# Linear attention on one core: tokens on partitions, kv times Wo multiplied once per batch and head, chunk output kept in PSUM

## The edit

The attention stage is written anew. In a slot the tokens of one 128-token tile lie on the partitions, and the four heads of a group lie along the row (4 x 128). The normaliser is a product with the spread key sums on GpSimd and a row sum on VectorE. The scaled queries are transposed on TensorE and multiplied with `mo`, which is kv times Wo of a head, multiplied once per batch and head and kept split; in every second chunk it is read back from memory. The output of a token tile stays in its PSUM bank over all 16 heads and is copied out once per chunk. Split Wq, split kv times Wo and the split turned inputs are stored in memory and loaded again. The bias of the queries is one more matmul. The order in which the normalisation and routing steps of earlier chunks stand in the queues changes too, and the loops over chunks and key tiles are now written out. The expert and shared stages are as before.

```diff
...
+            def load_wq(n, single):
+                g, b, sem_at = n % G, 2 if single else 0, in_wqs if single else in_wqd[n % 2]
+                at = wq_at(n, b)
+                sp.wait_ge(st_wq[g], 16 * KC)
+                if n - 2 < G:
+                    sp.wait_ge(st_wq[n - 2], 16 * KC)
+                if single:
+                    if n - 1 < G:
+                        sp.wait_ge(st_wq[n - 1], 16 * KC)
+                    sp.wait_ge(t_wqs, n)
+                else:
+                    sp.wait_ge(t_q, TPC * (n - 1))
+                sp.dma_start(wq[:, at:at + 2, :, :].rearrange("p b a n -> p b (a n)").bitcast(F32),
+                             wq_store[g, :, b:b + 2, :]).then_inc(sem_at, 16)
...
-            def sqn_low(n, j):
-                k = n * HPG + j
-                pool.wait_ge(a_sqh, k + 1)
-                pool.wait_ge(t_o, k)
-                pool.tensor_tensor(sqn_l[:, :], sqn[:, :], sqn_h[:, :].bitcast(F32),
-                                   ALU.subtract).then_inc(p_sql, 1)
+            def products(s):
+                b = s // (2 * G * TPC)
+                pool.wait_ge(d_sq, s + 1)
+                pool.wait_ge(a_ks, b + 1)
+                g = s // TPC % G
+                pool.tensor_tensor(tokens(q_exp[:, :]), tokens(sq[:, s % 2, :]),
+                                   ksum[:, b % 2, g * D:(g + 1) * D].rearrange("p (a d) -> p a d", a=1).to_broadcast(
+                                       [P, HPG, D]), ALU.mult).then_inc(p_prod, 1)
...
-            def norms(n, j):
-
-                k = n * HPG + j
-                dve.wait_ge(t_n, k + 1)
-                dve.wait_ge(t_b, k)
-                dve.tensor_scalar(rn[:, :], n_ps[:, 0:TPC], NORM_EPS, None, ALU.add).then_inc(d_rn, 1)
-                dve.wait_ge(d_rn, 2 * k + 1)
-                dve.reciprocal(rn[:, :], rn[:, :]).then_inc(d_rn, 1)
-
-            def normal(n, j):
-                k = n * HPG + j
-                dve.wait_ge(t_b, k + 1)
-                dve.wait_ge(p_sql, k)
-                dve.tensor_tensor(sqn[:, :], n_ps[:, :], sq[:, j % 2, :], ALU.mult).then_inc(d_sqn, 1)
...
+            def wq_low(i):
+                at = wq_at(i // KC, i % KC)
+                pool.wait_ge(a_wq, i + 1)
+                pool.tensor_tensor(wq[:, at, 1, :], raw[:, 2 + i % 2, :], wq[:, at, 0, :].bitcast(F32),
+                                   ALU.subtract).then_inc(p_wq, 1)
...
+            def normal(s):
+                dve.wait_ge(p_prod, s + 1)
+                dve.wait_ge(d_sqn, s)
+                dve.tensor_reduce(norm[:, :], tokens(q_exp[:, :]), AX.X, ALU.add).then_inc(d_rn, 1)
+                dve.wait_ge(d_rn, 3 * s + 1)
+                dve.tensor_scalar(norm[:, :], norm[:, :], NORM_EPS, None, ALU.add).then_inc(d_rn, 1)
+                dve.wait_ge(d_rn, 3 * s + 2)
+                dve.reciprocal(rn[:, :], norm[:, :]).then_inc(d_rn, 1)
+                dve.wait_ge(d_rn, 3 * s + 3)
+                dve.tensor_tensor(tokens(sq[:, s % 2, :]), tokens(sq[:, s % 2, :]),
+                                  rn[:, :].rearrange("p (j a) -> p j a", a=1).to_broadcast([P, HPG, D]),
+                                  ALU.mult).then_inc(d_sqn, 1)
+
+            def queries_low(s):
+                dve.wait_ge(a_th, s + 1)
+                dve.tensor_tensor(st[:, s % 2, 1, :], tr_ps[:, :], st[:, s % 2, 0, :].bitcast(F32),
+                                  ALU.subtract).then_inc(d_tl, 1)
...
+            def slot(c, g, t):
+                n, m = c * G + g, key_tile(c, g)
+                s, e1, e2 = TPC * n + t, post(c, 1), post(c, 2)
+                if m is not None and t == 0:
                     normed(m)
+                    scaled(m)
+                if m is not None and t == 2:
+                    keys(m)
+                    sum_keys(m)
+                if m is not None and t == 3:
+                    values_low(m, ka_ps)
+                if e1 is not None:
+                    if (g, t) == (0, 0):
+                        statistics(e1, (0, 1), stats1, d_stat1, d_y)
+                    if (g, t) == (0, 2):
+                        statistics(e1, (2, 3), stats1, d_stat1, d_y)
+                        aggregate(e1, stats1, mv1, d_stat1)
+                    if (g, t) == (0, 3):
+                        normal_output(e1)
+                    if (g, t) == (1, 0):
+                        residual(e1, (0, 1))
+                        statistics(e1, (0, 1), stats2, d_stat2, d_norm)
+                    if (g, t) == (1, 1):
+                        residual(e1, (2, 3))
+                        statistics(e1, (2, 3), stats2, d_stat2, d_norm)
+                        aggregate(e1, stats2, mv2, d_stat2)
+                    if (g, t) == (1, 2):
+                        normal_residual(e1)
+                    if g == 3 and t >= 1:
+                        choose(e1, t - 1)
+                if e2 is not None and (g, t) == (0, 1):
+                    slots_and_weights(e2)
+                if live(s):
+                    queries(s)
+                if e2 is not None and (g, t) == (0, 0):
+                    count_earlier(e2)
+                if t == 0 and makes(n):
+                    state_low(n, 0, ka_ps)
+                if t == 1 and makes(n):
+                    state_low(n, 2, kb_ps)
+                if m is not None and t == 3:
+                    state(m)
+                if live(s):
+                    normal(s)
+                if t == 0 and makes(n):
+                    state_low(n, 1, kb_ps)
+                if t == 1 and makes(n):
+                    state_low(n, 3, ka_ps)
+                if live(s - 1):
+                    queries_low(s - 1)
+                if m is not None and t == 0:
                     turned_low(m)
+                if t == 3 and makes(n + 1):
+                    group_state(n + 1)
...
+            def make(n, j, ps):
+                k = made(n) * HPG + j
+                pe.wait_ge(p_wo, k + 1)
+                pe.wait_ge(d_kvg, 2 * made(n) + 2)
+                three(pe, ps[:, :], (kv_h[:, :], kv_l[:, :]), (wo[:, k % 2, 0, :], wo[:, k % 2, 1, :])).then_inc(t_m, 1)
+
+            def query(s):
+                n, t = s // TPC, s % TPC
+                c, g = n // G, n % G
+                pe.wait_ge(a_q, 2 * s)
+                if g == 0:
+                    pe.wait_ge(in_xq[t], 16 * (c + 1))
+                if s == 0:
+                    pe.wait_ge(a_k, 2 * TPB)
+                if t == 0 and n >= G:
+                    pe.wait_ge(in_wqd[n % 2], 16 * ((n - G) // 2 + 1))
+                pe.matmul(q_ps[:, :], pick[:, g, :], brow[:, :], start=True, stop=False, skip_group_check=True)
+                order = (2, 3, 0, 1) if t == TPC - 1 else (0, 1, 2, 3)
+                for i, b in enumerate(order):
+                    at = wq_at(n, b)
+                    if t == 0 and n < G:
+                        pe.wait_ge(p_wq, KC * n + b + 1)
+                    if t == 0 and n >= G and b == 2:
+                        pe.wait_ge(in_wqs, 16 * (n - G + 1))
+                    last = three(pe, q_ps[:, :], (xq[:, t, 0, b, :], xq[:, t, 1, b, :]),
+                                 (wq[:, at, 0, :], wq[:, at, 1, :]), first=False, last=i == KC - 1)
+                    if t == TPC - 1 and i == 1:
+                        last.then_inc(t_wqs, 1)
+                last.then_inc(t_q, 1)
+
+            def turn_query(s):
+                pe.wait_ge(d_sqn, s + 1)
+                pe.wait_ge(d_tl, s)
+                for j in range(HPG):
+                    at = slice(j * D, (j + 1) * D)
+                    last = pe.transpose(tr_ps[:, at], sq[:, s % 2, at], ident[:, :])
+                last.then_inc(t_tr, 1)
+
+            def output(s):
+                n, t = s // TPC, s % TPC
+                c, g = n // G, n % G
+                pe.wait_ge(d_tl, s + 1)
+                if g == 0 and c > 0:
+                    pe.wait_ge(a_ev, TPC * (c - 1) + t + 1)
+                if t == 0 and makes(n):
+                    pe.wait_ge(d_ml, made(n) * HPG + HPG)
+                if t == 0 and not makes(n):
+                    pe.wait_ge(in_md[n % 2], 16 * (2 * (n // (2 * G)) + g // 2 + 1))
+                for i, j in enumerate((3, 0, 1, 2) if t == TPC - 1 else (0, 1, 2, 3)):
+                    at, w = slice(j * D, (j + 1) * D), m_at(n, j)
+                    if t == 0 and not makes(n) and j == 3:
+                        pe.wait_ge(in_ms, 16 * (n // (2 * G) * G + g + 1))
+                    last = three(pe, out_ps[t][:, :], (st[:, s % 2, 0, at], st[:, s % 2, 1, at]),
+                                 (mo[:, w, 0, :], mo[:, w, 1, :]), first=g == 0 and i == 0,
+                                 last=g == G - 1 and i == HPG - 1)
+                    if t == TPC - 1 and i == 0:
+                        last.then_inc(t_ms, 1)
+                last.then_inc(t_out, 1)
...
-            def norm(n, j):
-                k = n * HPG + j
```

(237 more changed lines are left out.)

943 lines of the change are left out of this document (440 added, 503 removed).

## The program it belongs to

```python
q = hidden_states @ Wq.T + bq           # k, v the same, with 4 heads
sq, sk = elu(q) + 1, elu(k) + 1
kv = einsum('bhsd,bhse->bhde', sk, v)
qkv = einsum('bhsd,bhde->bhse', sq, kv)
norm = einsum('bhsd,bhd->bhs', sq, sk.sum(axis=2))
attn = qkv / (norm[..., None] + EPS)
return attn.transpose(0, 2, 1, 3).reshape(b, s, H * D) @ Wo.T
# layer: x = x + layernorm(attention(layernorm(x)))
#        x = x + layernorm(top-4-of-32 experts + shared(layernorm(x)))
```

## Where the time went without the edit

| | |
|---|---|
| time of the kernel, median of 3 | 2114.03 us |
| span of the profiled execution | 2115.5 us |
| TensorE matmul, busy | 1932.1 us (91%) |
| TensorE weight load, busy (overlaps) | 1600.8 us (76%) |
| VectorE, busy | 1275.6 us (60%) |
| GpSimd, busy | 1042.5 us (49%) |
| ScalarE, busy | 859.9 us (41%) |
| HBM read and written | 192.63 and 92.27 MB |

### Profiler output for the unedited kernel

The page is one execution under the profiler, slowest core; times in us unless marked ns, Lnnn a source line. Parts: engine busy times, 40 slices in busy tenths (PEclk is TensorE's granted clock), DMA queues, the critical chain, the costliest instruction groups (busy, mean ns, idle before and its releaser), DMA issues. The chain is left out here.

```text
span 2115.5 us, 32814 instructions
## 1 busy us (share of the span) xinstructions
PE 1932.1 (91%) x9808; PEld 1600.8 (76%) x9808; DVE 1275.6 (60%) x2457; ACT 859.9 (41%) x1460; POOL 1042.5 (49%) x825
## 2 busy tenths in 40 slices
PE   6999999999999999999999999982599969999996
PEld 5788888887887878778788777762499958888875
DVE  4345447466566547736655736745478855666666
ACT  3344444443444434434444333320355544333331
POOL 1144544347446534634744745734677753444443
PEclk9999999999999999999999999985799989999998
DMA  2044522223222322222222232211599971232222
GB/s 87 30 155 164 191 75 85 79 67 117 78 69 79 98 66 67 95 72 68 76 75 84 77 101 70 93 55 53 193 324 318 319 261 60 90 90 73 78 63 80
DMA packets 128900, 231.29 MB, mean 109 GB/s; under 512 B 26118, under 2 KB 29062, under 8 KB 128520
## 3 DMA queue, kind: packets, MB, share of 16 engines
q1 hardware_dynamic: 99592, 201.06, 29.0%
q10 hardware_dynamic: 8704, 16.78, 2.1%
q0 software_dynamic: 20480, 11.94, 2.0%
HBM read 192.63 MB, written 92.27 MB: 135 GB/s over the span
## 5 line engine op out<-in xcount | busy, mean ns | idle before, releaser
L381 POOL TENSOR_TENSOR a_sqn_l<-a_sqn,a_sqn_h 128x512 fp32r<-128x512 f32 x128 | 164.9, 1288 | 464.6 <-ACT a_sqn_h L503 460.9
L71 PE MATMUL a_out_ps<-a_wo_h,a_o_h 128*128 128x512 f32 x512 | 222.0, 434 | 2.0 <-DVE a_o_l L685 2.0
L71 PE MATMUL a_q_ps<-a_xT_h,a_wq_h 128*128 (+1 forms) x512 | 211.3, 413 | 6.7 <-issue 5.2
L72 PE MATMUL a_out_ps<-a_wo_l,a_o_h 128*128 128x512 f32 x512 | 210.3, 411 | 0.0
L73 PE MATMUL a_out_ps<-a_wo_h,a_o_l 128*128 128x512 f32 x512 | 210.0, 410 | 0.0
L1524 POOL DMA_INDIRECT s_got<-expert_rows,s_slot x128 | 148.4, 1160 | 116.3 <-DVE s_slot L1683 59.4
L367 POOL TENSOR_TENSOR a_wq_l<-a_wq_raw,a_wq_h 128x512 fp32r<-128x512 f32 x129 | 166.9, 1294 | 78.4 <-ACT a_wq_h L483 78.2
L72 PE MATMUL a_q_ps<-a_xT_l,a_wq_h 128*128 (+1 forms) x512 | 204.6, 400 | 0.0
L73 PE MATMUL a_q_ps<-a_xT_h,a_wq_l 128*128 (+1 forms) x512 | 203.8, 398 | 0.0
L509 ACT ACTIVATE a_o_h<-a_o_ps 128x512 fp32r<-128x512 f32 x128 | 76.5, 598 | 295.1 <-PE a_o_ps L73 295.1
L503 ACT ACTIVATE a_sqn_h<-a_sqn 128x512 fp32r<-128x512 f32 x128 | 80.8, 632 | 273.1 <-DVE a_sqn L679 273.1
(11 more groups left out here) (232 smaller groups left out, 5153.6 us busy)
## 6 DMA issues: line engine op xcount, KB each, us to landing
a_wq_raw<-in_wq SPq DMA_DIRECT2D x130, 256.0 KB, 3.0
a_wo_raw<-in_wo SPq DMA_DIRECT2D x128, 256.0 KB, 2.6
slot_rows<-a_x_res SPq DMA_DIRECT2D x8, 2048.0 KB, 11.1
e_x_in<-slot_rows SPq DMA_DIRECT2D x32, 512.0 KB, 5.6
e_up<-in_up SPq DMA_DIRECT2D x32, 512.0 KB, 5.8
e_down<-in_down SPq DMA_DIRECT2D x32, 512.0 KB, 4.9
expert_rows<-e_y ACTq DMA_DIRECT2D x32, 512.0 KB, 6.2
a_x_in<-in_x SPq DMA_DIRECT2D x33, 256.0 KB, 3.3
```

What stands on the lines that cost most here:

```text
L71: pe.matmul(out, lhs[0], rhs[0], start=first, stop=False, skip_group_check=True)
L72: pe.matmul(out, lhs[0], rhs[1], start=False, stop=False, skip_group_check=True)
L381: pool.tensor_tensor(sqn_l[:, :], sqn[:, :], sqn_h[:, :].bitcast(F32), ALU.subtract).then_inc(p_sql, 1)
```

## Expected

The prediction took TensorE to bound the attention stage: 2,114 us minus 119 us leaving its queue plus 60 us of returning waits gives 2,055 us, range 1,985 to 2,130, with 0.72 for faster by over 1%.

## Timing with the edit

The edit saved 3.0% of the run time.

The kernel after takes 2053.93 us (median of 4 runs, 2049.38 to 2057.65) against 2115.94 us before in the same session; the ratio is 0.9698, 95% interval 0.9668 to 0.9729.

What follows compares the result with a forecast made beforehand.

Steps and rivals of the forecast that it cites:

- What leaves TensorE's queue sets the gain: Attention stage: TensorE bounds it, so what counts is what leaves its queue and whether the new order keeps it fed.
- the three terms: Sum for the whole kernel: 2,114 us before, minus 119 us leaving TensorE, plus 60 us of waits coming back.
- That GpSimd and ScalarE were no limit, so that their relief is only slack: Attention slots: GpSimd's three 1.29 us splits become one product plus 80 splits in all, ScalarE loses three of six passes; only slack.
- The size of what leaves, 119 us: TensorE per slot: normaliser 0.81 and attending 0.70 us go, bias 0.23 and kv times Wo 0.35 come; net 0.93 us.
- What comes back, 60 us from VectorE's chain, the weight reload and the first weight splits: Attention stage: output matmuls wait on VectorE's queue, the 1 MB query-weight reload and first three weight splits; 60 us together.
- The chain itself: VectorE's queue per slot, elu sum through scaling to the previous slot's low split: about 5.1 us of 7 to 9 us.
- Slower clock: Attention stage: waits lower TensorE's clock, named only within the way to slower, about 2,190 us.
- the slower case: Whole kernel: outcome slower than before, chance 0.15; its strongest way ends at about 2,190 us.
- The strongest way to slower: Attention slots: VectorE's chain with normalisation and routing sets slot length, chunk some 170 instead of 160 us; about 2,190 us.

## Afterwards

### Why the prediction came out right, and where its steps missed

The main cause of the 62 us: the attention stage is bound by TensorE, and the change takes 149 us of work out of TensorE's queue, of which 88 us came back as idle time (74) and slower clock (14). The prediction had 119 us out and 60 us back, and its sum of 2,055 us met the measured 2053.93 us because both terms were about 30 us too small. That the sum came out to 1 us is luck; the mechanism in outline, work out of TensorE's queue less some waits, held, but where the waits come from it had only in part.

**What leaves TensorE's queue sets the gain: right.** Taking only the normaliser's matmuls from the kernel before, with all splits left in place, gave 2047.87 instead of 2118 us. Leaving out all but the first two heads' loads and splits of Wo in the kernel before, with TensorE's work as it was, gave 2081.66 instead of 2117 us, and that was idle time and clock, not work. The prices read for it, 12 matmuls at 0.23 us and a normaliser block of 0.81 us, held. The attention stage, put at 140 to 1,415 us, runs from 101 to 1,423 us in the trace of before; that enters none of the three terms.

**That GpSimd and ScalarE were no limit, so that their relief is only slack: true of the kernel before, but not beyond it.** Without the normaliser's matmuls 102 us of work left the kernel before, and 46 us came back as idle time, with the waits for two of the splits up from 5.9 to 51.6 us. In the kernel after, GpSimd is busy 39% of the span and yet ends last in front of the product of kv and Wo, as told below.

**The size of what leaves, 119 us: too small by 30 us.** The prediction priced a slot at 0.93 us less. Undisturbed slots of the two traces show 7.62 us before (first query matmul at 1301.65, the next slot's at 1309.27) and 6.23 us after (1297.12 to 1303.35); less the 0.35 us a slot for the products of kv and Wo that is 1.04 us, or 133 us in 128 slots. Part of what was missing is the matmul right behind the normaliser's block: its successor starts 0.32 us after it, instead of 0.23 us. The work in the windows fell by 149 us, so about 16 us lie outside the slots' main sequence. A part of it shows in the bias of the keys and values, whose row matmul of two partitions held the queue 0.42 us (613.04 to 613.46) and now, on 128 partitions, holds it 0.24 or 0.32 us: some 7 us for the 48 of them. The rest stays open.

**What comes back, 60 us from VectorE's chain, the weight reload and the first weight splits: too small, and a part of the cause was missed.** The normaliser's chain was a real cost: without it (GpSimd's product and VectorE's sum and scaling) the kernel after took 2005.84 us, 48 us less. Not all of that is VectorE's chain: 19 us came from the wait for its split queries, 12 us from the wait for Wo's fourth head, whose split stands behind the product in GpSimd's queue, and 19 us from the clock. The chain itself, estimated at 5.1 us, ran 4.5 us where nothing else stood in it (1,348.84 to 1,353.32 us on VectorE), as its first step, the elu sum, took 0.69 us and not 0.99. The reload of 1 MB of query weights cost no wait that the trace of after shows, and the splits of the first groups' query weights cost 3.7 us. What the prediction left out is the path of Wo into the new product: a head is loaded, split by ScalarE and GpSimd, and only then multiplied, with two buffers for it. TensorE stood still for 70.9 us in front of that product:

```profile
PE a_ka_ps L66 <- issue: 48.8, 16, 6.1
PE a_ka_ps L66 <- POOL a_wo L444: 22.1, 4, 8.0
```

With only the first two heads of Wo loaded and split the kernel after took 1925.26 us, 129 us less, the largest share of anything tried. Engine passes and transfers go with that cut, so 129 us is the price of the whole path, not of the waits alone. Moving one load a slot ahead and one split ahead of the normaliser's product in GpSimd's queue, with all work kept, gave 2009.58 us. With only two heads of Wo split and the normaliser left out the kernel took 1893.94 us with 13 us idle in the stage: these two hold nearly all that came back, and the other loads of split operands, which that kernel keeps, hold little.

**Slower clock: named as a risk in the slower case, but in the likely one it has a price too.** In windows of 20 us that hold a wait of 4 us or more the granted clock is 0.78 to 0.94, and after such a wait the matmuls follow one another every 0.43 us instead of 0.23 us (TensorE's timeline of after, right behind a wait of 7.8 us):

```profile
209.69 0.77 PE L66 MATMUL a_ka_ps<-a_wo,a_kv_h 128*128 128x512 f32 x1 [7.76 <-POOL a_wo L444]
210.26 0.63 PE L67 MATMUL a_ka_ps<-a_wo,a_kv_h 128*128 128x512 f32 x1
210.68 0.63 PE L68 MATMUL a_ka_ps<-a_wo,a_kv_l 128*128 128x512 f32 x1
```

The loss is 49 us in the stage, against 35 us before, and most of it goes with the waits: cutting 89 us of idle time by splitting only two heads of Wo also cut 38 us of slow clock. Twice in the stage, though, the clock fell with no wait before it, right behind the 32 narrow matmuls of the routing (128x32), during which the engine counts as busy; from 412 to 422 us it is busy throughout and the granted clock is 0.66:

```profile
411.81 4.20 PE L1129 MATMUL a_kb_ps<-a_gate,a_xt_norm 128*128 128x32 f32 x32
415.82 0.77 PE L66 MATMUL a_out_ps<-a_mo,a_st 128*128 128x512 f32 x1
416.39 0.63 PE L67 MATMUL a_out_ps<-a_mo,a_st 128*128 128x512 f32 x1
416.82 0.63 PE L68 MATMUL a_out_ps<-a_mo,a_st 128*128 128x512 f32 x1
```

The other time is at 1,319.70 us; together the two cost some 7 of the 49 us, and behind the other five such blocks the clock stayed full. The Trainium skill's page "TensorE: Matmul & The Clock Gate" (Part 1) says that the array runs at 1.2 or 2.4 GHz and that idle time brings the lower one; the 0.43 and 0.23 us and the falls behind the waits agree, and the two falls behind narrow matmuls came without idle time.

**The strongest way to slower**, that VectorE's chain sets every slot and a chunk takes 170 us, did not happen: the stage of eight chunks took 1,261 us, or 158 us a chunk. Only in the last chunk, where a slot has neither key work nor products of kv and Wo, did TensorE wait for the split queries slot after slot, five times in a row from 1,253 to 1,285 us, for 0.9 to 2.6 us each.

### What to carry to other kernels

Price what a change takes from the bound engine by the distance between the starts of the same instruction in two successive undisturbed slots, and count a new operand's whole path (load, each split, product) in every queue that it passes, not only the engine that multiplies. A wait costs more than its length where the clock falls behind it: here 89 us of idle time carried 38 us of clock. An engine that is busy 39% of the span can still be what the bound engine waits for. When a queue's order leaves a load one slot late, moving it and its split ahead can be worth nearly as much (44 us) as taking a whole chain away (48 us).

### What the runs showed of the hardware that was not expected

Some VectorE instructions grew long while GpSimd worked, and the profile books that as busy time, not as waiting. In the kernel after, VectorE's addition on 128x4 numbers mostly takes 0.17 us, but here it began 0.02 us after a GpSimd split and ended with it (timeline of after):

```profile
840.55 1.26 POOL L444 TENSOR_TENSOR a_wo<-a_raw,a_wo 128x512 fp32r<-128x512 f32 x1 [0.73 <-ACT a_wo L560]
840.57 1.26 DVE L753 TENSOR_SCALAR a_norm<-a_norm 128x4 f32<-128x4 f32 x1
841.87 0.18 DVE L755 RECIPROCAL a_rn<-a_norm 128x4 f32<-128x4 f32 x1
```

The low split of kv took 1144 ns on average in the kernel after and 475 ns with only two heads of Wo split; in the kernel before, the scaling of a key tile's input fell from 1426 to 587 ns by the same cut. The Trainium skill's page "SBUF — State Buffer" (Who interferes with whom) says that VectorE and GpSimd hold a pair of ports in turn, each for a whole instruction, and that VectorE's `tensor_scalar` can be one that waits for it; these rows agree.
